# Odd slots turned inside out: the transposes of the exponentials go behind the other PE jobs of the slot

## The chip, the cores and the metric

The kernel runs on one core of one Trainium2 chip, in one launch. The metric is the time of the device in microseconds (us), over the whole program. PE is TensorE, DVE is VectorE, ACT is ScalarE; SP is the engine that issues most of the DMAs.

## The reference, cut to what matters

A small language-model tower: a token stage (embedding, attention with 4 heads, layernorms), then an attention with 16 heads whose scores get a contextual position term (CoPE), then routed experts. The change touches the second one alone. For each of 4 batches and 16 heads, with 1024 queries and 1024 keys and 64 numbers per head:

```
q, k, v = heads(x @ Wq), heads(x @ Wk), heads(x @ Wv)
sim  = q k^T * scale
G    = sigmoid(sim);  P = min(sum of G over the keys from here to the end, 63)
E    = q @ pos_emb;   w = P - floor(P)
sim  = sim + w * E[ceil(P)] + (1 - w) * E[floor(P)]
out  = softmax(sim) v;  rows = rows + out @ Wout + b_out
```

Only the last 160 keys (rows are held in reversed order, so they stand first) need the position term one by one, for P is at its limit for all others; the kernel builds that term out of hinge functions, with tables by PE and sums by DVE.

## The kernel before, in words

The stage is `cope_stage`. It works on pairs of heads, NPAIR = 32 of them (`pair`), and on T = 8 tiles of 128 queries in each. The program of every engine is the same list of slots `(i, t)`, with `i` from -2 to 32 and `t` from 0 to 7. In slot `(i, t)`, with `n = 8 i + t + 1`:

- PE first multiplies the scores of tile n (`scores`, L715, two heads `e`, into two PSUM tensors of 1024 columns). In even slots the products of the exponentials and the values follow (`products`, L742: a quarter of a pair, two query tiles). Then come the jobs that `turns(i, t)` lists. Each job fills one of three PSUM banks (`bank`, NB = 3), in rotation over the list of all jobs; `take` (L694) makes PE wait until ACT has read the job three places earlier.
- The jobs: four "T" jobs of tile 8 i + t (`turn_exps`, L728, each four transposes of `ex`), which need the exponentials that ACT wrote at the end of the slot before; and others, for this pair and for the two ahead: "q", "k", "kt" (L755, L778: projections), "gate" (L792, L795), "key" (L805), "V" (L769: values), "P" (L820, L823: sums of gates), "X" and "Y" (L840: hinge tables), "bc" (L852: reciprocals spread over partitions), "out" (L866: output projection). Y and four gates stand in slot 1, V and two outs in slot 3, P, V, P in slot 5, two k and two outs in slot 7.
- ACT copies the scores of tile n out of PSUM (`copy(n, e)`, L930), reads each bank of the slot's jobs (`turned_exps`, L922, for T; one line for each other kind), and ends the slot with the exponentials of tile n (`exps(n)`, L937), which need the maxima. At the end of slot 3 stands `class_rows` (L989), at the end of slot 6 `check` (L996, L998).
- DVE, for tile n, adds the position term to the first 160 columns (L1169) and takes the negated maximum (L1172), both in `maxima(n)`. Around it stand the hinge sums of the next pair (`hinge_slot`, L1140 and L1145; `first_hinge`, L1120 to L1131, in slot 7, which waits for the last X read), `classes` (L1157, slot 3), `recips` (L1178, slots 3 and 7, waiting for `exps` of the tile of that slot), `normalise` (L1183, slots 1 and 5) and `add_rows` (L1188, slots 0 and 4).

So the order is written out by hand: nothing is scheduled at run time, and each engine walks through its list in order. SP's DMAs wait on counts of filled banks (`number("k", ...)`, `number("V", ...)`, `number("out", ...)`). The count of a job is its place in the list, so a change of `turns` renumbers the jobs and changes which of the three banks each one takes.

In every slot before the change the T jobs stand first in PE's list, and ACT reads them first, in the odd slots with the second score copy between the second and the third of them.

Of the kernel before, what the change touches and what calls it, by code (L numbers as in the profile page):

```python
# [16 lines left out]
T = S // P  # L17
# [5 lines left out]
NPAIR = B * H2 // 2  # L23
# [525 lines left out]
def cope_stage(nc, keep, a, saved, turned):  # L549
# [3 lines left out]
    with ExitStack() as ctx:  # L553
# [53 lines left out]
        def turns(i, t):  # L607

            jobs = []
            if 0 <= i < NPAIR:  # L610
                jobs += [("T", i, 4 * t + x, "act") for x in range(4)]
            if t == 0:
                jobs += [("bc", i - 1, 1, "act"), ("q", i + 2, 0, "act"), ("q", i + 2, 1, "act"), ("kt", i + 2, 0, "act")]
            elif t == 1:
                for x in (0, 2, 4):
                    jobs += [("Y", i + 1, x, "act"), ("Y", i + 1, x + 1, "act")]
                    jobs += [("gate", i + 2, x, "act"), ("gate", i + 2, x + 1, "act")] if x < 4 else []
            elif t == 2:
                jobs += [("key", i + 2, h, "act") for h in range(2)]
            elif t == 3:  # L620
                jobs += [("V", i + 2, 0, "act")] + [("out", i - 1, x, "act") for x in (2, 3)]
            elif t == 4:
                jobs += [("bc", i, 0, "act")] + [("gate", i + 2, x, "act") for x in (4, 5)] + [("P", i + 2, x, "act") for x in (0, 1)]
            elif t == 5:
                jobs += [("P", i + 2, x, "act") for x in (2, 3)] + [("V", i + 2, 1, "act")] + [("P", i + 2, x, "act") for x in (4, 5)]
            elif t == 6:
                jobs += [("X", i + 2, x, "act") for x in range(6)]
            else:
                jobs += [("k", i + 2, h, "act") for h in range(2)] + [("out", i, x, "act") for x in (0, 1)]
            return [j for j in jobs if 0 <= j[1] < NPAIR]  # L630

        steps = range(-2, NPAIR + 1)
# [7 lines left out]
        def number(kind, pair, x, who="act"):  # L640
            return info[(kind, pair, x, who)][1]
# [260 lines left out]
        def _(act):  # L902
# [7 lines left out]
            def full(j):  # L910
                act.wait_ge(s_fa, info[j][1])
                return bank_of(j)

            def turned_exps(j):

                _, pair, x, _ = j
                t, e, h = x // 4, x // 2 % 2, x % 2
                w = full(j)
                quarter = QUARTERS * pair + t // 2
                if t % 2 == 0 and quarter:  # L920
                    act.wait_ge(s_pv, quarter)
                nc.scalar.activation(exT[:, e, 4 * h:4 * h + 4, t % 2 * P:(t % 2 + 1) * P],  # L922
                                     w[:, :].rearrange("p (k q) -> p k q", k=4), ACT.Copy).then_inc(s_ra, 1)

            def copy(n, e):

                act.wait_ge(s_S, 2 * n + e + 1)
                if n:
                    act.wait_ge(s_exp, 2 * (n - 1) + e + 1)
                nc.scalar.activation(sx[e][:, :], score[e][:, :], ACT.Copy).then_inc(s_cp, 1)  # L930
# [9 lines left out]
            def keys(j):  # L940

                _, pair, h, _ = j
                w, kp = full(j), k[pair % 2]
                bias = pmix[:, 2 * ENTRIES:2 * ENTRIES + 1]
                if h == 0:
                    nc.scalar.activation(kp[:, 0:TAIL], kg[:, :], ACT.Copy)
                    nc.scalar.activation(kp[:, TAIL:HB], w[:, TAIL:HB], ACT.Identity, bias=bias, scale=DH ** -0.5).then_inc(s_ra, 1)
                else:
                    nc.scalar.activation(kp[:, HB:S], w[:, :], ACT.Identity, bias=bias, scale=DH ** -0.5).then_inc(s_ra, 1)
# [97 lines left out]
            def other(j):  # L1047

                kind, pair, x, _ = j
                if kind == "q":  # L1050
                    nc.scalar.activation(q[pair % 3][:, x * HB:(x + 1) * HB], full(j)[:, :], ACT.Copy).then_inc(s_ra, 1)
                elif kind == "k":
                    keys(j)
                elif kind == "V":
                    values(j)
                elif kind == "kt":
                    tail_keys(j)
                elif kind == "gate":
                    gates(j)
                elif kind == "P":  # L1060
                    sums(j)
                elif kind in ("X", "Y"):
                    table(j)
                elif kind == "key":
                    key(j)
                elif kind == "out":
                    back(j)
                else:
                    spread(j)

            for i, t in slots:
                jobs = [j for j in turns(i, t) if j[3] == "act"]
                turned, others = [j for j in jobs if j[0] == "T"], [j for j in jobs if j[0] != "T"]
                n = i * T + t + 1
                more = 0 <= n < NPAIR * T
                if more:
                    copy(n, 0)
                if more and t % 2 == 0:
                    copy(n, 1)
                for j in turned[:2]:  # L1080
                    turned_exps(j)
                if more and t % 2:
                    copy(n, 1)
                for j in turned[2:]:
                    turned_exps(j)
                for j in others:
                    other(j)
                if more:
                    exps(n)
                if t == 3 and 0 <= i + 2 < NPAIR:  # L1090
                    class_rows(i + 2)
                if t == 6 and 0 <= i + 2 < NPAIR:
                    check(i + 2)

        @block.vector
        def _(dve):
# [64 lines left out]
            def maxima(n):  # L1161

                pair, t = divmod(n, T)
                if t == 0:
                    dve.wait_ge(s_f, pair + 1)
                for e in range(2):
                    dve.wait_ge(s_cp, 2 * n + e + 1)
                    tail = sx[e][:, 0:TAIL].rearrange("p (a r) -> p a r", r=PER)
                    nc.vector.tensor_tensor(tail, tail, f[pair % 2][:, :, e * T + t, :], ALU.add).then_inc(s_fsum, 1)  # L1169
                for e in range(2):  # L1170
                    dve.wait_ge(s_fsum, 2 * n + e + 1)
                    nc.vector.reduce_max(nmx[:, pair % 2, t, e:e + 1], sx[e][:, :], AX, negate=True).then_inc(s_max, 1)  # L1172

            def recips(pair, h):
                dve.wait_ge(s_exp, 2 * (T * pair + HALF_TILES * (h + 1)))
                if 2 * pair + h:
                    dve.wait_ge(s_ra, number("bc", pair if h else pair - 1, 0 if h else 1))
                nc.vector.reciprocal(rc[:, :, :], ssum[:, pair % 2, h * HALF_TILES:(h + 1) * HALF_TILES, :]).then_inc(s_rc, 1)  # L1178
# [12 lines left out]
            def hinge_slot(pair, m, part):  # L1191

                if not 0 <= pair < NPAIR:
                    return
                some = PORTIONS[m]
                if m == 0 and part == 0:
                    first_hinge(pair)
                    return
                here = 0 if m == 0 else (len(some) + 1) // 2
                for n in some[:here] if part == 0 else some[here:]:  # L1200
                    hinge(pair, n)

            for i, t in slots:
                pair, m = (i + 2, 0) if t == T - 1 else (i + 1, t + 1)
                hinge_slot(pair, m, 0)
                if t == 3 and 0 <= i + 2 < NPAIR:
                    classes(i + 2)
                if t == 3 and 0 <= i < NPAIR:
                    recips(i, 0)
                if t == 7 and 0 <= i < NPAIR:  # L1210
                    recips(i, 1)
                if t == 5 and 0 <= i < NPAIR:
                    normalise(i, 0)
                if t == 1 and 0 <= i - 1 < NPAIR:
                    normalise(i - 1, 1)
                n = i * T + t + 1
                if 0 <= n < NPAIR * T:
                    maxima(n)
                hinge_slot(pair, m, 1)
                if t == 0 and 0 <= i - 1 < NPAIR:  # L1220
                    if i == 1:
                        dve.wait_ge(s_saved, 16)
                    add_rows(i - 1, 0)
                if t == 4 and 0 <= i - 1 < NPAIR:
                    add_rows(i - 1, 1)
# [628 lines left out]
```

## Time and profile before

| what | value |
|---|---|
| median of 3 runs | 4875.12 us (4871.52 to 4875.7) |
| the profiled execution, its own time | 4871.31 us |
| its span, first to last instruction | 4869.7 us |
| mean granted TensorE clock | 0.92 of full |
| PE, DVE, ACT busy | 4028.7, 3183.6, 2795.5 us |
| first and last start of a T job (L728) | 672.9 and 4076.6 us |

Busy time is a share of the whole span; the stage of the change takes the middle of it, and before and behind it the other stages run with the same engines. In the rows below a slot begins where its score matmuls (L715) begin on PE. The timeline rows give start, length, engine, line, operation, tiles and count, and in square brackets how long the engine was idle ahead of it and who released it. The granted clock has two levels, 1.2 GHz (0.5) and 2.4 GHz (1.0), and a number in between is a mean over a stretch.

### The profile page before, as it was taken

To read this page: it belongs to the slowest core of one execution; us is meant where nothing else is said; L and a number is where in the kernel's file an instruction comes from. 1 tells how busy PE (TensorE), PEld (TensorE's weight loads), DVE (VectorE), ACT (ScalarE), POOL (GpSimd) and SP (SyncE) were. 2 spreads that over 40 slices of the span, in tenths; PEclk is the share of its full clock that TensorE was granted. 3 is DMA by queue.
4 is the path that set the end of the run, shared out by engine and by line. 5 is a ranking of instruction groups with operands and counts; after the bars stand their busy time and mean duration, and the time that the engine had idled before them with its cause. 6 is when DMAs were issued, how large, how long until landed. Compare 5 with 4: busy or idle time off the path is not lost. (4 is left out here: it accounts for less than half of the span.)

```text
span 4869.7 us, 60603 instructions
## 1 busy us (share of the span) xinstructions
PE 4028.7 (83%) x23754; PEld 2546.0 (52%) x23754; DVE 3183.6 (65%) x3474; ACT 2795.5 (57%) x4832; POOL 162.4 (3%) x180
## 2 busy tenths in 40 slices
PE   7998578888888888888888888888888886179992
PEld 3343345555555555555555555555555554146661
DVE  3667388778777878778778877778778884200002
ACT  3454256677767766677767766676767765011110
POOL 2000000000000000000000000000000000400005
PEclk9999789999999999999999999999999998589996
DMA  2000200000000000000000000000000000121113
GB/s 55 1 9 18 61 5 5 5 5 8 14 5 5 6 5 5 5 5 17 5 5 5 6 5 5 14 5 8 5 5 5 6 2 2 56 100 69 69 43 112
DMA packets 86713, 94.63 MB, mean 19 GB/s; under 512 B 20080, under 2 KB 75120, under 8 KB 86448
## 3 DMA queue, kind: packets, MB, share of 16 engines
q1 hardware_dynamic: 76592, 61.59, 4.1%
q0 software_dynamic: 9856, 29.37, 1.8%
q8 instruction: 183, 3.00, 0.3%
q14 instruction: 82, 0.67, 0.0%
HBM read 61.57 MB, written 29.36 MB: 19 GB/s over the span
## 5 line engine op out<-in xcount | busy, mean ns | idle before, releaser
L1140 DVE SCALAR_TENSOR_TENSOR tmp<-p,tab 128x2560 f32<-128x2560 f32 (+6 forms) x448 | 804.1, 1795 | 113.4 <-ACT tab L1029 108.6
L1145 DVE TENSOR_TENSOR f<-f,tmp 128x2560 f32<-128x2560 f32 (+6 forms) x448 | 806.8, 1801 | 15.4
L728 PE MATMUL bank<-ident,ex 128*128 128x128 f32 x4096 | 580.8, 283 | 239.4 <-ACT exT L922 173.9
L728 PEld LDWEIGHTS bank<-ident,ex 128*128 128x128 f32 x4096 | 443.4, 142 | 466.4 <-issue 256.1
L922 ACT ACTIVATE exT<-bank 128x512 f32<-128x512 f32 x1024 | 543.7, 608 | 113.9 <-PE bank L728 113.9
L1172 DVE TENSOR_REDUCE nmx<-sx 128x1 f32<-128x1024 f32 x512 | 598.4, 1210 | 0.0
L937 ACT ACTIVATE ex<-sx,nmx 128x1024 f32<-128x1024 f32 x512 | 582.5, 1144 | 19.2 <-DVE nmx L1172 18.4
L930 ACT ACTIVATE sx<-score 128x1024 f32<-128x1024 f32 x512 | 508.2, 1020 | 1.0
L715 PE MATMUL score<-k,q 64*128 64x512 f32 x2048 | 503.0, 606 | 0.0
L742 PE MATMUL pv<-exT,values 128*64 128x256 f32 x4096 | 470.3, 382 | 3.0 <-DVE prod L1183 3.0
L742 PEld LDWEIGHTS pv<-exT,values 128*64 128x64 f32 x4096 | 283.3, 137 | 228.5 <-issue 98.6
L1169 DVE TENSOR_TENSOR sx<-sx,f 128x160 f32<-128x160 f32 x512 | 150.4, 317 | 369.4 <-ACT sx L930 366.3
L840 PE MATMUL bank<-pmix,q 64*128 64x170 f32 x2048 | 272.8, 331 | 133.1 <-ACT tab L1029 77.6
L820 PE MATMUL bank<-upto,early 128*128 128x165 f32 x1024 | 258.9, 386 | 76.4 <-ACT exT L922 37.8
L1743 DVE COPY y<-py 128x512 f32<-128x512 f32 x32 | 22.1, 691 | 437.0 <-PE py L1714 437.0
L840 PEld LDWEIGHTS bank<-pmix,q 64*128 64x128 f32 x2048 | 189.8, 194 | 213.6 <-ACT tab L1029 92.7
L1009 ACT ACTIVATE p<-bank 128x495 f32<-128x495 f32 (+1 forms) x192 | 100.5, 581 | 332.0 <-PE bank L823 332.0
L1029 ACT ACTIVATE tab<-bank 128x510 f32<-128x510 f32 (+3 forms) x384 | 204.5, 561 | 146.4 <-PE bank L840 146.4
L715 PEld LDWEIGHTS score<-k,q 64*128 64x128 f32 x2048 | 185.5, 186 | 170.3 <-issue 167.8
L840 PE MATMUL bank<-pmix,qfast 64*128 64x170 f32 x2048 | 262.9, 319 | 0.0
L755 PE MATMUL bank<-hT,wqk 128*128 128x512 f32 x512 | 253.5, 641 | 4.3 <-issue 2.9
L820 PEld LDWEIGHTS bank<-upto,early 128*128 128x128 f32 x1024 | 187.7, 233 | 123.1 <-ACT late L977 63.5
(185 smaller groups left out, 5229.2 us busy)
## 6 DMA issues: line engine op xcount, KB each, us to landing
w<-in_L_ffn_w SPq DMA_DIRECT2D x16, 1024.0 KB, 11.2
x<-sorted_rows SPq DMA_DIRECT2D x8, 1024.0 KB, 6.3
sorted_results<-y POOLq DMA_DIRECT2D x8, 1024.0 KB, 11.2
turned_rows<-hT SPq DMA_DIRECT2D x4, 1024.0 KB, 4.3
saved_rows<-rows SPq DMA_DIRECT2D x1, 4096.0 KB, 14.1
hT<-turned_rows SPq DMA_DIRECT2D x4, 1024.0 KB, 5.4
wqk<-in_L_attn_Wq SPq DMA_DIRECT2D x32, 128.0 KB, 2.3
wqk<-in_L_attn_Wkv SPq DMA_DIRECT2D x32, 128.0 KB, 2.4
```

The source lines that it names most:

```text
L715: last = nc.tensor.matmul(score[e][:, h * HB:(h + 1) * HB], qp[at, t * P:(t + 1) * P], kp[at, h * HB:(h + 1) * HB], start=True, stop=True)
L728: last = nc.tensor.transpose(w[:, i * P:(i + 1) * P], ex[e][:, kt * P:(kt + 1) * P], ident[:, :])
L742: last = nc.tensor.matmul(pv[at, half], v[pair % 3][:, kt, at], exT[:, e, kt, :], start=(kt == 0), stop=(kt == T - 1))
L755: last = nc.tensor.matmul(w[:, :], wqk[:, 0 if kind == "q" else 1, c, :], hT[:, c, h * HB:(h + 1) * HB], start=(c == 0), stop=(c == KC - 1))
L820: nc.tensor.matmul(ws[e][:, i * WIDE:(i + 1) * WIDE], early[:, e, tile], upto[:, :], start=True, stop=False)
L840: last = nc.tensor.matmul(ws[e][:, i * NX:(i + 1) * NX], by[at, t * P:(t + 1) * P], pmix[at, c * ENTRIES + first:c * ENTRIES + first + NX] ...
L922: nc.scalar.activation(exT[:, e, 4 * h:4 * h + 4, t % 2 * P:(t % 2 + 1) * P], w[:, :].rearrange("p (k q) -> p k q", k=4), ACT.Copy).then_i ...
L930: nc.scalar.activation(sx[e][:, :], score[e][:, :], ACT.Copy).then_inc(s_cp, 1)
L937: nc.scalar.activation(ex[e][:, :], sx[e][:, :], ACT.Exp, bias=nmx[:, pair % 2, t, e:e + 1], accum_out=ssum[:, pair % 2, t, e:e + 1]).then ...
L1140: chain.link(nc.vector.scalar_tensor_tensor(line.rearrange("p (c r) -> p c r", r=PER), p2s[pair % 2][:, a0:a1, :, :].rearrange("p a t r -> ...
L1145: last = nc.vector.tensor_tensor(part, part, line, ALU.add)
L1172: nc.vector.reduce_max(nmx[:, pair % 2, t, e:e + 1], sx[e][:, :], AX, negate=True).then_inc(s_max, 1)
```

## The change

In odd slots the T jobs stand behind the slot's other jobs in `turns`, and so on PE; in even slots they stay first. ACT copies both heads' scores at the start of every slot and then reads the banks in just the order of `turns`. On DVE `recips` goes from ahead of `maxima` to behind it.

```diff
         def turns(i, t):
             jobs = []
-            if 0 <= i < NPAIR:
-                jobs += [("T", i, 4 * t + x, "act") for x in range(4)]
             if t == 0:
...
             else:
                 jobs += [("k", i + 2, h, "act") for h in range(2)] + [("out", i, x, "act") for x in (0, 1)]
+            turned = [("T", i, 4 * t + x, "act") for x in range(4)]
+            jobs = jobs + turned if t % 2 else turned + jobs
             return [j for j in jobs if 0 <= j[1] < NPAIR]
...
             for i, t in slots:
-                jobs = [j for j in turns(i, t) if j[3] == "act"]
-                turned, others = [j for j in jobs if j[0] == "T"], [j for j in jobs if j[0] != "T"]
                 n = i * T + t + 1
                 more = 0 <= n < NPAIR * T
-                if more:
-                    copy(n, 0)
-                if more and t % 2 == 0:
-                    copy(n, 1)
-                for j in turned[:2]:
-                    turned_exps(j)
-                if more and t % 2:
-                    copy(n, 1)
-                for j in turned[2:]:
-                    turned_exps(j)
-                for j in others:
-                    other(j)
+                for e in range(2 if more else 0):
+                    copy(n, e)
+                for j in turns(i, t):
+                    turned_exps(j) if j[0] == "T" else other(j)
                 if more:
                     exps(n)
...
                 if t == 3 and 0 <= i + 2 < NPAIR:
                     classes(i + 2)
-                if t == 3 and 0 <= i < NPAIR:
-                    recips(i, 0)
-                if t == 7 and 0 <= i < NPAIR:
-                    recips(i, 1)
                 if t == 5 and 0 <= i < NPAIR:
                     normalise(i, 0)
...
                 if 0 <= n < NPAIR * T:
                     maxima(n)
+                if t == 3 and 0 <= i < NPAIR:
+                    recips(i, 0)
+                if t == 7 and 0 <= i < NPAIR:
+                    recips(i, 1)
                 hinge_slot(pair, m, 1)
```

## Rows read from the trace of the kernel before

**Rows 1.** The page: busy time by engine, and the granted clock in 40 slices.
```profile
PE 4028.7 (83%) x23754; PEld 2546.0 (52%) x23754; DVE 3183.6 (65%) x3474; ACT 2795.5 (57%) x4832; POOL 162.4 (3%) x180
PEclk9999789999999999999999999999999998589996
```

**Rows 2.** L946 (slot 7, once a pair) from 660 us: first and last start.
```profile
L946 ACT ACTIVATE k<-kgate x31: 332/336/337, 665.6 to 3941.5; 128x160 f32<-128x160 f32 x31
```

**Rows 3.** Busy us by stretch; granted clock fourth from the end: one pair's slots 0 to 7.
```profile
2306.41:2319.12 12.71, 12.71 (x86) 7.56 (x85) 12.08 (x9) 8.38 (x14) 0.00 (x0) 1.00 0.07 22
2319.12:2336.13 17.01, 14.54 (x98) 9.50 (x99) 10.06 (x8) 11.47 (x22) 0.00 (x0) 0.90 0.00 1
2336.13:2345.43 9.30, 9.30 (x68) 5.07 (x64) 8.13 (x7) 7.54 (x13) 0.00 (x0) 1.00 0.01 2
2345.43:2354.12 8.69, 7.84 (x50) 5.61 (x48) 8.59 (x9) 7.83 (x13) 0.00 (x0) 1.00 0.00 0
2354.12:2369.38 15.26, 13.90 (x102) 8.74 (x102) 15.09 (x11) 10.65 (x16) 0.00 (x0) 1.00 0.03 10
2369.38:2386.90 17.52, 14.67 (x84) 11.07 (x84) 14.88 (x15) 9.06 (x15) 0.00 (x0) 0.81 0.01 1
2386.90:2402.40 15.50, 12.78 (x125) 9.38 (x125) 4.78 (x8) 10.88 (x20) 0.00 (x0) 1.00 0.00 0
2402.40:2415.06 12.66, 9.41 (x44) 5.31 (x41) 10.91 (x14) 10.97 (x22) 0.00 (x0) 1.00 0.04 10
```

**Rows 4.** The same view: slots 1, 5 and 7 of the pair before it.
```profile
2208.89:2224.35 15.46, 13.21 (x98) 8.12 (x99) 10.63 (x8) 11.42 (x22) 0.00 (x0) 1.00 0.01 2
2257.59:2276.72 19.13, 16.29 (x85) 12.53 (x84) 14.89 (x15) 9.05 (x15) 0.00 (x0) 0.73 0.00 0
2292.20:2306.41 14.21, 10.94 (x45) 6.16 (x41) 12.22 (x14) 11.00 (x22) 0.00 (x0) 0.88 0.03 10
```

**Rows 5.** Timeline of PE in slots 3, 5 and 7.
```profile
2350.44 2.02 PE L769 MATMUL bank<-wv,hT 128*128 128x128 f32 x16
...
2376.54 0.80 PE L820 MATMUL bank<-upto,early 128*128 128x165 f32 x4 [1.26 <-ACT exT L922]
...
2384.85 0.73 PE L820 MATMUL bank<-upto,early 128*128 128x165 f32 x4
...
2386.90 1.94 PE L715 MATMUL score<-k,q 64*128 64x512 f32 x8
...
2409.30 0.63 PE L728 MATMUL bank<-ident,ex 128*128 128x128 f32 x4 [2.40 <-ACT exT L922]
```

**Rows 6.** Timeline of ACT from slot 7's start: exponentials, `check`, copy, T reads.
```profile
2403.81 1.17 ACT L937 ACTIVATE ex<-sx,nmx 128x1024 f32<-128x1024 f32 x1
...
2406.07 1.15 ACT L996 ACTIVATE late<-p 128x512 f32<-128x512 f32 x1
...
2407.67 1.00 ACT L930 ACTIVATE sx<-score 128x1024 f32<-128x1024 f32 x1
2408.57 1.08 ACT L922 ACTIVATE exT<-bank 128x512 f32<-128x512 f32 x2
```

**Rows 7.** Timeline of PE in slot 1: Y tables and gates at the full clock.
```profile
2330.98 0.56 PE L840 MATMUL bank<-pmix,q 64*128 64x170 f32 x4 [0.22 <-ACT early L974]
...
2332.79 2.08 PE L792 MATMUL bank<-q,kgate 64*96 64x512 f32 x4
2334.90 0.56 PE L840 MATMUL bank<-pmix,q 64*128 64x170 f32 x4
...
2336.13 1.91 PE L715 MATMUL score<-k,q 64*128 64x512 f32 x8
```

**Rows 8.** Timeline of DVE in slot 7: `first_hinge` begins, and the maxima.
```profile
2403.98 0.85 DVE L1120 TENSOR_TENSOR tmp<-p,most 128x384 f32<-128x384 f32 x1 [7.41 <-ACT tab L1029]
...
2412.24 2.34 DVE L1172 TENSOR_REDUCE nmx<-sx 128x1 f32<-128x1024 f32 x2
```

## The prediction

> **What bounds the kernel now.** I read the page first, then the table of stretches slot by slot for one pair, then the timelines of PE, ACT and DVE side by side. PE is busy for 83% of the span, DVE for 65%, and the granted clock is a little under full nearly everywhere [rows 1]. One pair takes (3941.5 - 665.6) / 30 = 109.2 us, thirty times in a row [rows 2]. The two pairs behind those hold no work for pairs ahead; they and the other stages are left as they are in the sum.
>
> The slots of one pair [rows 3] are of two kinds. In slots 0 and 2 PE is busy for the whole slot. In slot 4 it waits 1.4 us and in slot 6 2.7 us for banks, at full clock. In the odd slots it waits 17.01 - 14.54 = 2.5, 0.85, 2.85 and 3.25 us, and in two of them the granted clock falls (0.90 and 0.81). The pair ahead shows the same slots with the falls placed otherwise: 1.00, 0.73 and 0.88 in slots 1, 5 and 7 [rows 4]. So the means of both are 16.2 us for slot 1, 18.3 for slot 5 and 13.4 for slot 7. With 12.7, 9.3, 8.7, 15.3 and 15.5 for the others the sum is 109.4, which is the 109.2 of rows 2 within 0.2.
>
> Why PE waits there: in an odd slot the list goes from the scores straight to the four T jobs, with no products between. The last T job needs a bank that ACT has not read yet, since ACT is still at the exponentials of the slot before and at the score copies. The job behind the T jobs waits again, 1.26 us in slot 5, and in slot 7 the fourth T job waits 2.40 us [rows 5]. Neither ACT (76.8 us of the 108.7, the eight rows added) nor DVE (84.5) fills the pair [rows 3]. PE's path bounds it, by way of short hand-offs with ACT.
>
> **The change, slot by slot.** No instruction is added or removed. The even slots keep their order on PE and on ACT, so I leave them at 12.7, 9.3, 15.3 and 15.5. The durations on ACT that I use: both exponentials 2.26 (2406.07 - 2403.81), `check` 1.60, one score copy 0.90 in a row of others, a T read 0.5 behind another and some 0.6 alone, `check` being in slot 6 only [rows 6]. A bank read that PE waits for costs the 0.6 of the read and about 0.15 for the signal, which I take from the starts in the two timelines.
>
> Slot 3: PE's work is 7.84, ACT's 7.83 [rows 3]. V and the outs now run while ACT is at its exponentials and copies. The T banks are then the ones of V and out, which ACT reads 4.8 to 6.4 us into the slot, and PE arrives at 5.6. I take 7.8, a gain of 0.9.
>
> Slot 1: PE's work at full clock is at most the 13.2 of the pair with clock 1.00 [rows 4]. Ten Y and gate jobs run through three banks. PE reaches the fourth of them 1.9 + 1.8 + 1.0 = 4.7 us into the slot (scores from 2386.90 on are 1.9 [rows 5], three Y tiles 2332.79 - 2330.98 = 1.8, a gate 1.05 [rows 7]). ACT reads the first at 0.8 + 2.26 + 1.8 = 4.9 and is done at 5.5. That is a wait of 0.9; later ones are 0.1 to 0.2, and part of these lies in the 13.2. I take 14.1 against 16.2: gain 2.1.
>
> Slot 5: at full clock the work is scores 1.9, P of two tiles 2386.90 - 2384.85 = 2.05, P of three tiles half as much again, 3.1, V 1.9 (2.02 less what overlaps the next), T 2.1 [rows 5]: 11.05. The banks that P, V and P need are those of gates and sums which ACT has read before its exponentials. The T jobs find theirs read at the pace of ACT, 0.45 more in all. I take 11.5 against 18.3: gain 6.8. Of this 2.4 is waiting, and 4.4 is the low clock. This is the largest term and hangs on the clock.
>
> Slot 7: here ACT sets the pace. From the slot's start it goes through the last X read (1.4), the exponentials (2.26), `check` (1.6) and, now ahead of all bank reads, both copies (1.8): 7.1 us. Then two k and two outs, 2.4, and four T reads, 2.1: 11.6. PE's last T job ends 0.6 before that read, so 11.0 against 13.4: gain 2.4.
>
> The gains are 0.9 + 2.1 + 6.8 + 2.4 = 12.2 us a pair. From that I take 1.0 back, because slot 7 keeps a wait of about 1.6 us in the middle (out's bank, which is k's), and the wait of 2.40 there was followed by a low clock in one pair of two, at 14.21 - 12.66 = 1.55. That leaves 11.2, so a pair takes 98.0.
>
> **Bounds.** If no low clock is left, 12.2 or with smaller hand-offs 12.7 a pair. If all of it stays, see the first rival. The score copies moved ahead cost PE nothing that rows show in slots 1, 3 and 5, since only T reads stood between them; they bring the second maximum's input 1 us earlier. `recips` waited for ACT's exponentials in front of `maxima`. Now it stands behind `maxima` and ahead of the second hinge part; behind it in DVE's queue is only that. Its reader is the "bc" job, first in line behind the T jobs of the next slot, some 5 us later. The most it can give is the few tenths that `maxima` comes earlier, in two slots, and the most it can cost is its own 0.2 us; I take 0. SP waits on filled banks of "k", "V" and "out", which now fill earlier, so its weight loads start no later.
>
> **DVE as the next bound.** In slot 7 `first_hinge` starts 1.6 us into the slot, and the maxima end at 2414.6, 12.2 into it, the first of them at 11.0 [rows 8]. ACT wants the first at 11.6. So DVE is late by nothing, with 0.6 to spare. In slots 3 and 4 DVE has 8.6 + 15.1 us of work in what becomes 23.1 [rows 3]; it starts slot 3 with some lag, and by my walk the first maximum of slot 3 comes 6.6 us into the slot and is wanted at 8.5. In the pair as a whole 84.5 us of work (87 with the links between) stand against 98.
>
> **Sum.** 30 pairs x 11.2 = 336 us. The profiled execution took 4871.3 us, 1.6 more than its span of 4869.7, and 3.8 less than the median of 4875.1. 4871.3 - 336 = 4535, and I forecast 4535 us.
>
> **Rivals.**
>
> *The clock stays low (15%).* The falls follow stretches with short waits, and the new odd slots are not free of these. They are spread over more jobs. All that remains low would cost what it costs now: busy 14.67 and 16.29 less 11.1 in slot 5, 4.4 on average, and 1.3 and 1.55 in one pair of two for slots 1 and 7, 5.8 together. Then a pair gains 12.2 - 5.8 = 6.4, in all 192, time 4679; with half of it 4600. For it: the falls come with no single wait longer than 2.4 us. Against it: slot 6 waits 2.7 us in three parts at 1.00 [rows 3], and slot 1's remaining waits are shorter.
> The Trainium skill ("TensorE: Matmul & The Clock Gate", section "A second HAM failure mode: psum-queue depth-cycling") says that PE which cycles through PSUM banks and idles a little between groups of matmuls can swing between its two clock levels. By that rule the changed slots, with more bank hand-offs among ten Y and gate jobs, would keep the low clock, and the time would be that of this rival; slot 6 in this trace, whose X jobs cycle through banks just so at clock 1.00, speaks against it.
>
> *DVE takes over (8%).* If its lag from slot 1 on is 2 us more than in my walk, the maxima of slots 3 and 7 come late and a pair loses some 2 to 3 of its gain: 30 x 8.5 = 255, time 4616. For it: 15.09 of 15.26 us busy in slot 4. Against it: 7.41 us idle ahead of `first_hinge` [rows 8].
>
> *The order was of no account (3%).* If ACT's reads were the bound in the odd slots, another order of the same reads would give the same time, 4871. ACT's 11.5, 7.8, 9.1 and 11.0 us in slots of 17.0, 8.7, 17.5 and 12.7 speak against it, except in slot 3.
>
> *Slower: lock-step (4%).* ACT now takes the banks strictly in PE's order and behind both copies. With three banks each job could then wait for the read of the one three places before. The odd slots have 38 jobs a pair (16 T, 10 Y and gates, 3 V and outs, 5 P and V, 4 k and outs). With 0.6 of read exposed on each that is 22.8 us against the 12.2 gained: 10.6 more a pair, 4871 + 318 = 5189. It decides from 0.32 us a job. My walk finds 3.5 us exposed over all 38, 0.1 each. For it: the X jobs of slot 6, where PE waits 2.7 us over six jobs, 0.45 each, though there each job has two ACT instructions to wait for.
>
> **How the numbers follow.** The forecast has 70%, its own range 4490 (12.7 a pair) to 4585 (9.5). The range of 8 in 10 must take in half of the clock rival and the DVE rival: 4490 to 4655. A change of less than 0.2% (about 10 us) can't be told from none here. Faster 0.93 (forecast, clock, DVE), same 0.03, slower 0.04.
>
> **What would show it.** Right: the period of L946 is near 98 us; the table by slot reads near 14.1, 7.8, 11.5 and 11.0 in the odd slots and unchanged in the even ones; the clock of slot 5 is 1.00; PE's waits for L922's reads ahead of T and of P are gone; DVE's idle time ahead of L1169 shrinks most. Wrong: clock below 0.9 in slot 5 (first rival); ACT's exponentials waiting for L1172 by more than a few us over the run (DVE); or PE waits of 0.3 us and more ahead of most jobs in slots 1 and 5 (lock-step).

## The result and the profile after

The changed kernel takes 4513.7 us in the median (4513.0 to 4531.4), against 4875.3 before: a ratio of 0.927, with a 95% interval of 0.9246 to 0.9292. The forecast was 4535, within 4490 to 4655. The profiled execution took 4513.0 us with a span of 4511.3, so 358.4 us less span than before.

The row that answers to [rows 2] gives the period, as (last start - first start) / 30:

```profile
L946 ACT ACTIVATE k<-kgate x31: 330/332/337, 661.8 to 3575.7; 128x160 f32<-128x160 f32 x31
```

A pair takes 97.1 us where it took 109.2, and 30 x 12.1 = 362 us. The stages ahead ended 3.8 us earlier in this execution, and what lies behind the last of these starts took 7.4 us longer (4511.3 - 3575.7 = 935.6 against 928.2 before). 362.0 + 3.8 - 7.4 = 358.4.

The table of stretches for slots 0 to 7 of one pair answers to [rows 3] (us, busy time of PE, PEld, DVE, ACT and POOL, then the granted clock, DMA share, GB/s):

```profile
2319.10:2331.81 12.71, 12.71 (x85) 7.54 (x84) 12.64 (x11) 8.53 (x15) 0.00 (x0) 1.00 0.01 2
2331.81:2345.77 13.96, 12.95 (x97) 8.16 (x97) 13.38 (x10) 11.38 (x23) 0.00 (x0) 1.00 0.00 0
2345.77:2355.15 9.38, 9.38 (x65) 5.09 (x64) 8.87 (x7) 7.55 (x13) 0.00 (x0) 1.00 0.01 2
2355.15:2362.68 7.53, 7.53 (x51) 5.69 (x49) 7.42 (x8) 7.41 (x13) 0.00 (x0) 1.00 0.06 17
2362.68:2377.98 15.30, 13.89 (x102) 8.74 (x102) 15.13 (x12) 10.80 (x17) 0.00 (x0) 1.00 0.00 1
2377.98:2389.43 11.45, 11.38 (x85) 8.53 (x83) 11.28 (x12) 9.05 (x16) 0.00 (x0) 1.00 0.01 1
2389.43:2404.97 15.54, 12.81 (x122) 9.41 (x123) 7.75 (x12) 10.88 (x20) 0.00 (x0) 1.00 0.01 2
2404.97:2415.84 10.87, 9.36 (x45) 5.32 (x41) 9.12 (x11) 10.49 (x22) 0.00 (x0) 1.00 0.13 36
```

PE is busy for the whole of slot 3 and all but 0.07 us of slot 5 now, and the granted clock is full in every slot of this pair. What PE still waits for in the odd slots are two hand-offs, in its timeline for slots 1 and 7:

```profile
2337.33 1.10 PE L792 MATMUL bank<-q,kgate 64*96 64x512 f32 x2 [0.95 <-ACT tab L1029]
...
2316.14 1.13 PE L866 MATMUL bank<-wout,prod 128*128 128x256 f32 x4 [1.51 <-ACT k L947]
```

These are the gate that waits for the first Y read (0.95; the forecast had 0.9) and the out that waits for k's read (1.51; 1.6).

One pair can mislead where the clock falls in some pairs only. So here are means over 28 pairs (1 to 28), worked out from the starts of the score matmuls in each trace, with the time at the low clock added up over the eight slots. The rows below the first two are the experiments of the next section. The table is the base of all that follows:

| kernel | slot 0 | 1 | 2 | 3 | 4 | 5 | 6 | 7 | pair | low clock in a pair |
|---|---|---|---|---|---|---|---|---|---|---|
| before | 12.71 | 16.40 | 9.31 | 8.69 | 15.25 | 18.12 | 15.49 | 13.24 | 109.2 | 11.6 |
| after | 12.71 | 14.38 | 9.38 | 7.52 | 15.30 | 11.45 | 15.54 | 10.87 | 97.2 | 1.0 |
| late_slot5 | 12.71 | 16.18 | 9.31 | 8.69 | 15.25 | 11.44 | 15.54 | 13.87 | 103.0 | 4.0 |
| late_slots17 | 12.71 | 14.46 | 9.38 | 8.69 | 15.25 | 15.87 | 15.49 | 10.88 | 102.7 | 4.3 |
| late_slot3 | 12.71 | 16.51 | 9.31 | 7.52 | 15.41 | 15.67 | 15.49 | 13.46 | 106.1 | 6.8 |
| filler2 | 12.71 | 17.56 | 9.31 | 8.68 | 15.26 | 16.71 | 15.49 | 12.66 | 108.4 | 1.7 |
| filler_slot0 | 14.43 | 15.92 | 9.31 | 8.69 | 15.25 | 18.05 | 15.49 | 13.17 | 110.3 | 10.1 |
| copies_first | 12.71 | 15.84 | 9.31 | 9.60 | 15.25 | 18.86 | 15.49 | 15.58 | 112.6 | 16.2 |
| recips_first | 12.71 | 14.53 | 9.38 | 7.52 | 15.30 | 11.45 | 15.54 | 10.87 | 97.3 | 1.3 |
| copy_behind | 12.71 | 14.27 | 9.38 | 7.52 | 15.31 | 11.45 | 15.54 | 10.61 | 96.8 | 0.7 |
| gates_first | 12.71 | 14.44 | 9.38 | 7.52 | 13.64 | 11.44 | 15.54 | 10.88 | 95.6 | 1.1 |
| all_three | 12.71 | 14.08 | 9.38 | 7.52 | 13.63 | 11.44 | 15.54 | 9.09 | 93.4 | 0.2 |

### The profile page after: what moved, and what is told of

Read it like the earlier page. It is cut to its first block and busy times, and to the rows that moved or that the text cites. A ratio compares the mean times of both kernels' runs of the same rounds, so it can differ in the third digit from the quotient of the medians.

```text
span 4511.3 us, 60604 instructions
## 1 busy us (share of the span) xinstructions
PE 3866.1 (86%) x23754; PEld 2437.8 (54%) x23754; DVE 3181.4 (71%) x3474; ACT 2775.2 (62%) x4832; POOL 162.9 (4%) x180
## 5 line engine op out<-in xcount | busy, mean ns | idle before, releaser
L922 ACT ACTIVATE exT<-bank 128x512 f32<-128x512 f32 x1024 | 535.8, 607 | 134.1 <-PE bank L728 134.0
L937 ACT ACTIVATE ex<-sx,nmx 128x1024 f32<-128x1024 f32 x512 | 585.7, 1156 | 19.4 <-DVE nmx L1162 18.6
L728 PE MATMUL bank<-ident,ex 128*128 128x128 f32 x4096 | 543.1, 279 | 49.9 <-ACT exT L922 28.2
L930 ACT ACTIVATE sx<-score 128x1024 f32<-128x1024 f32 x512 | 494.2, 1021 | 2.3 <-PE score L715 1.3
L840 PE MATMUL bank<-pmix,q 64*128 64x170 f32 x2048 | 263.7, 325 | 92.0 <-ACT tab L1029 78.6
L1718 ACT ACTIVATE hT<-ph 128x512 f32<-128x512 f32 x128 | 76.4, 597 | 299.0 <-PE ph L1695 299.0
L840 PE MATMUL bank<-pmix,qfast 64*128 64x170 f32 x2048 | 252.6, 312 | 0.0
L755 PE MATMUL bank<-hT,wqk 128*128 128x512 f32 x512 | 242.6, 617 | 4.7 <-issue 2.9
L820 PE MATMUL bank<-upto,early 128*128 128x165 f32 x1024 | 212.3, 330 | 38.5 <-ACT late L977 37.0
L305 ACT ACTIVATE probs<-score,nmx 128x1024 f32<-128x1024 f32 x128 | 142.4, 1113 | 165.4 <-DVE nmx L208 165.4
L1695 PE MATMUL ph<-xT,w 128*128 128x512 f32 x512 | 223.9, 598 | 6.6 <-DVE xT L1728 6.6
```

The costliest lines, as they stand in the source:

```text
L728: last = nc.tensor.transpose(w[:, i * P:(i + 1) * P], ex[e][:, kt * P:(kt + 1) * P], ident[:, :])
L755: last = nc.tensor.matmul(w[:, :], wqk[:, 0 if kind == "q" else 1, c, :], hT[:, c, h * HB:(h + 1) * HB], start=(c == 0), stop=(c == KC - 1))
L840: last = nc.tensor.matmul(ws[e][:, i * NX:(i + 1) * NX], by[at, t * P:(t + 1) * P], pmix[at, c * ENTRIES + first:c * ENTRIES + first + NX] ...
L937: nc.scalar.activation(ex[e][:, :], sx[e][:, :], ACT.Exp, bias=nmx[:, pair % 2, t, e:e + 1], accum_out=ssum[:, pair % 2, t, e:e + 1]).then ...
L1695: last = nc.tensor.matmul(ph[j % 3][:, :], w1[i][:, c, f * P:(f + 1) * P], xT[:, c, h * HB:(h + 1) * HB], start=(c == 0), stop=(c == KC - 1))
```

## The experiments

**One slot at a time.** Three kernels put the T jobs behind the others in some odd slots only; the other slots keep the order of before on PE and on ACT. The edit of the changed kernel, with {SLOTS} standing for (5,), (1, 7) or (3,):

```diff
-            jobs = jobs + turned if t % 2 else turned + jobs
+            jobs = jobs + turned if t in {SLOTS} else turned + jobs
...
-                for e in range(2 if more else 0):
-                    copy(n, e)
-                for j in turns(i, t):
+                jobs = turns(i, t)
+                split = 2 if t % 2 and t not in {SLOTS} and jobs and jobs[0][0] == "T" else 0
+                if more:
+                    copy(n, 0)
+                if more and not split:
+                    copy(n, 1)
+                for x, j in enumerate(jobs):
+                    if more and split and x == split:
+                        copy(n, 1)
                     turned_exps(j) if j[0] == "T" else other(j)
```

> The changed kernel with the T jobs behind the others in slot 5 alone; slots 1, 3 and 7 have PE's and ACT's order of before. My theory: slot 5's gain is its own, 2.4 us of waits and 4.4 of low clock, 6.8 a pair, 204 us over 30 pairs, so about 4671 (4655 to 4690), clock 1.00 in slot 5. Rival, the clock is owed to the stage as a whole and stays low in slot 5 as long as the other odd slots wait: only the 2.4, 72 us, 4803.

Measured: 4686.9 us, ratio 0.9626 (0.9610 to 0.9642), so 186 us faster than its runs of before. Slot 5 went from 18.1 to 11.44 and has the clock at 1.00 while slots 1 and 7 still wait:

```profile
1968.15:1979.60 11.45, 11.38 (x85) 8.54 (x83) 11.28 (x12) 9.05 (x16) 0.00 (x0) 1.00 0.01 2
```

The rival (4803) falls. 204 was expected; slot 7, though untouched, rose from 13.24 to 13.87 with more low clock (2.4 us a pair where it was 1.3).

> The T jobs behind the others in slots 1 and 7 alone. My theory: 2.1 and 2.4 less a small rest, 4.0 to 4.5 a pair, 120 to 135 us, so 4740 to 4755, and slot 5 keeps 17.5 to 19 us and its low clock. Rival, a saving in one slot is given back in the next because ACT or DVE paces the pair: under 60 us, above 4815.

Measured: 4690.4 us, ratio 0.9634 (0.9618 to 0.9650), 182 us faster, more than expected. Slots 1 and 7 gave 1.9 and 2.4, as expected. But slot 5, with its order untouched, fell from 18.1 to 15.9. That part of the expectation missed.

> The T jobs behind the others in slot 3 alone. My theory: 0.9 to 1.2 us a pair, 27 to 35 us, so 4840 to 4848, the clock elsewhere as before. Rival, ACT and DVE bound slot 3 (7.8 us of ACT's work in 8.7), so nothing comes of it: 4870 to 4880. If slots 3, 5 and 1 with 7 add up to the whole 362 us within 30, the slots are independent.

Measured: 4778.2 us, ratio 0.9808 (0.9792 to 0.9825), 94 us faster, three times what was expected. Slot 3 gave 1.17 of it. Slot 5, again with the order of before, gave 2.45. Here are two slots 5 of this kernel, in successive pairs:

```profile
1898.59:1913.04 14.45, 11.60 (x84) 8.48 (x84) 14.24 (x13) 9.06 (x15) 0.00 (x0) 1.00 0.01 1
2001.62:2019.16 17.54, 14.70 (x85) 11.14 (x84) 15.80 (x15) 9.05 (x15) 0.00 (x0) 0.81 0.01 1
```

They hold the same instructions and the same 2.85 us of PE waiting. One has clock 1.00 and takes 14.45 us, the other 0.81 and 17.54. Up to four pairs in a row came out as the first and the next one or two as the second; in late_slots17 the two kinds alternate over long stretches. In the kernel before all 28 were like the second or longer. So a slot with such waits may lose the clock, but need not. The three kernels add up to 186 + 182 + 94 = 462 us where the whole change gives 362: part of slot 5's low clock is counted in each.

**More work in place of waiting.** The kernel before, with idempotent extra work:

```diff
-                        last = nc.tensor.matmul(score[e][:, h * HB:(h + 1) * HB], ...)
+                        for again in range(3 if e and n > 0 and (n - 1) % T in (1, 5, 7) else 1):
+                            last = nc.tensor.matmul(score[e][:, h * HB:(h + 1) * HB], ...)
```

> The kernel before, its order untouched, with the score matmuls of the second head issued three times instead of once in slots 1, 5 and 7: 1.9 us more of PE work in each, in place of waiting. The scores are the same. Theory, the clock falls because PE waits there: the low clock goes (5.8 us a pair, 174 us) and the filler costs some 0.5 us a slot where it delays the first T read, 45 us, so the kernel with more work is faster, about 4745 (4720 to 4790). Rival, the low clock follows the kind of work, not the waits: it stays and the time rises to 4915 or more.

Measured: 4858.0 us, ratio 0.9966 (0.9957 to 0.9976). With more work it is 15 us faster than before; the expected size, 4745, missed. The direction is that of the theory: the low clock fell from 11.6 to 1.7 us a pair, where the rival had it stay. What is left is in slot 5, in 7 of the 28 pairs, although the wait of 1.3 us stands there in all of them. In slots 1 and 5 of one pair the clock is full, and PE waits 1.3 us in each where it waited 2.5 and 2.85:

```profile
1987.80:2005.35 17.55, 16.26 (x106) 9.72 (x106) 10.66 (x8) 11.53 (x22) 0.00 (x0) 1.00 0.00 1
...
2038.60:2054.52 15.92, 14.65 (x93) 10.09 (x92) 13.87 (x14) 9.19 (x15) 0.00 (x0) 1.00 0.00 1
```

What missed was the price of the filler. I took 1.9 us a slot. The timeline of the next kernel, where slot 0 has four repeated matmuls behind the eight usual ones, shows 0.43 us for each:

```profile
1994.01 3.70 PE L716 MATMUL score<-k,q 64*128 64x512 f32 x12
```

The eight usual ones come in pairs, one of each head, 64 rows each: their starts are 0.007 us apart within a pair and 0.42 to 0.53 from one pair to the next, so that all eight take 1.9 us. The repeats are for one head only, and they too start 0.43 us apart. The filler was thus 8 x 0.43 = 3.4 us a slot, of which 2.1 showed in slot 1 (17.56 against 15.45 at full clock), 1.5 in slot 5 (15.92 against 14.45) and nothing in slot 7. So the filler cost 3.6 us a pair, and the clock gave back 4.4: 5.2 that the low clock cost before (18.12 - 14.45, 16.40 - 15.45 and 13.24 - 12.66 in slots 5, 1 and 7), less the 0.8 that slot 5 still lost (16.71 - 15.92).

> The kernel before, with the score matmuls of the second head issued twice instead of once in slot 0 alone, 0.96 us more of PE work a pair in a slot where PE never waits. The waits of slots 1, 5 and 7 are as before. Late_slot3 left slot 5's order alone, yet its mean went from 18.1 to 15.7 us, with 2.7 instead of 8.2 us at the low clock. Theory, how much of the low clock a waiting slot gets depends on when in time it comes, and the period of 109.2 us happened to bring slot 5 into it in every pair: with a period moved by 1 us low clock in slot 5 changes by over 2 us in either direction, most likely down, so that the kernel with more work is faster than before, 4800 to 4870. Rival, the low clock hangs on the slot's own work and waits: slot 5 stays at 18.1 and the time rises by 29 us to about 4902.

The same edit with `range(2 if ... (n - 1) % T == 0 else 1)`. Measured: 4910.1 us, ratio 1.0077 (1.0061 to 1.0094), slower. Slot 5 stayed at 18.05, and slot 0 rose by 1.72 (four unpaired matmuls). My theory falls in this form: moving the period by 1.1 us (109.2 to 110.3) left slot 5 with 7.9 of its 8.2 us at the low clock. That identical slots 5 come out both ways in late_slot3 still stands; what decides between them was not found. With the plain repeat in slot 0, which fills no wait, the time rises, and with the repeats in the waiting slots it falls. So it is the place of the added work that counts, and what sets those slots apart is that PE waits in them.

**ACT's copies alone.** The kernel before with both copies first in the odd slots, PE's order untouched:

```diff
-                if more and t % 2 == 0:
+                if more:
                     copy(n, 1)
                 for j in turned[:2]:
                     turned_exps(j)
-                if more and t % 2:
-                    copy(n, 1)
```

> The kernel before with both score copies ahead of the T reads in the odd slots, PE's order untouched. By the bank waits: the Y and P jobs of slots 1 and 5 wait for the third T read, which ends at the same moment, so 0 there; V in slot 3 and k in slot 7 come after a fourth T job that waits 0.9 us longer, 1.8 a pair, 54 us slower, about 4927. The low clock can move this by some 50 us either way through the period, as in late_slot3. Rival: the copy's place is all the gain in slot 7, then it is faster.

Measured: 4973.7 us, ratio 1.0208 (1.0191 to 1.0225), 102 us slower. The expectation was 4927. Slot 3 rose by the 0.9 expected. Slot 7 rose by 2.3, not 0.9: its waits grew by the 0.9 (13.57 at the shortest, against 12.66 before), and the clock fell in it more often. Slot 5, where nothing was expected, rose by 0.7 with 10.2 us at the low clock where it had 8.2. So the waits are 1.8 of the 3.4 us a pair, and the rest came with the clock. This is one such slot 7:

```profile
2115.09:2131.49 16.40, 12.22 (x44) 6.59 (x40) 14.61 (x15) 11.10 (x22) 0.00 (x0) 0.79 0.03 8
```

So this part of the change, by itself, costs 2%. Behind the new order the reads that stand behind the copies are needed later, and the place of the second copy is worth only a few tenths of a us a pair (copy_behind, below).

**`recips` alone.** The changed kernel with `recips` back ahead of `maxima`.

> The changed kernel with recips back ahead of maxima in slots 3 and 7. My theory: it is worth nothing, 4514 within 10 us, since the exponentials it waits for are long written when DVE gets there. Rival: DVE has little slack in slots 3 and 7 at the shorter period, so a wait ahead of the maxima passes on to ACT: 0.3 us or more a pair, over 4523.

Measured: 4515.2 us (4508.5 to 4526.5), ratio to before 0.9261 (0.9246 to 0.9277), where the changed kernel has 0.9269. No difference; the slots agree but for slot 1, where low clock comes and goes.

**The second copy behind the first read.** The changed kernel, slots 1 and 7:

```diff
-                for e in range(2 if more else 0):
-                    copy(n, e)
-                for j in turns(i, t):
+                jobs = turns(i, t)
+                behind = 1 if t in (1, 7) and len(jobs) > 1 else 0
+                if more:
+                    copy(n, 0)
+                for x, j in enumerate(jobs):
+                    if more and x == behind:
+                        copy(n, 1)
                     turned_exps(j) if j[0] == "T" else other(j)
+                if more and not jobs:
+                    copy(n, 1)
```

> The changed kernel with the second score copy behind the first bank read in slots 1 and 7. Slot 1's remaining wait of 0.95 us is for the first Y read, which then comes 0.9 earlier: slot 1 from 14.0 to 13.1. Slot 7 is paced by ACT, whose work is the same, so 10.9 within 0.2. About 27 us, 4487. Rival: slot 1 is given back by DVE, whose input comes later: 4514.

Measured: 4502.8 us, ratio 0.9238 (0.9223 to 0.9253), 11 us below the changed kernel and not 27. The two intervals overlap, but the slots tell them apart: slot 7 is 0.26 shorter, 8 us over 30 pairs. The first wait of slot 1 went, and came back one job later, at the Y job behind the gates, since ACT is at the copy then:

```profile
2339.46 0.56 PE L840 MATMUL bank<-pmix,q 64*128 64x170 f32 x4 [0.86 <-ACT early L974]
```

Slot 1 at full clock is 13.95, as in the changed kernel; its mean moved by 0.1 with the low clock in it. The expectation for slot 1 missed: it counted one bank and not the next.

**Short waits elsewhere.** The changed kernel with slot 4 in another order:

```diff
             jobs = jobs + turned if t % 2 else turned + jobs
+            if t == 4:
+                gs = [j for j in jobs if j[0] == "gate"]
+                jobs = gs + turned + [j for j in jobs if j[0] in ("bc", "P")]
```

> The changed kernel with the order of slot 4 changed: the two gates, then the four T jobs, then bc and the two P jobs. If short bank waits are what is left on PE's path, as the theory has it, slot 4 loses its waits of 0.72 (T behind the score copies) and 0.69 (P behind the gates' read) and gets back some 0.4 at the end: 15.3 to 14.4, 27 us, about 4487. Rival, the same as with the second copy behind the first read: a wait that goes comes back one job later, under 10 us.

Measured: 4470.3 us, ratio to before 0.9172 (0.9157 to 0.9188), 43 us below the changed kernel. Slot 4 has no wait left, where 0.4 was expected to stay:

```profile
1860.40:1874.04 13.64, 13.64 (x102) 8.79 (x102) 13.47 (x12) 10.62 (x17) 0.00 (x0) 1.00 0.00 1
```

The last one takes both edits together and moves `check`:

```diff
+                pending = t == 0 and 0 <= i + 1 < NPAIR
...
+                    if pending and j[0] == "q":
+                        check(i + 1)
+                        pending = False
...
+                if pending:
+                    check(i + 1)
...
-                if t == 6 and 0 <= i + 2 < NPAIR:
-                    check(i + 2)
```

> The changed kernel with slot 4 as in gates_first, the second score copy behind the first bank read in slots 1 and 7, and ACT's check moved from the end of slot 6 to slot 0 of the next pair, ahead of the first q read, where ACT waits 1.3 and 1.1 us for PE. Slot 7 is paced by ACT (11.6 us from its start to its exponentials, 1.6 of it check), so it should fall from 10.9 to 9.3 and slot 0 stay at 12.7, unless the maxima hold ACT, which come 11.0 us into slot 7 at the earliest: this would cost up to 1 us in slot 0. Slot 4 gives 0.9 and slot 1 some 0.3. In all 2.0 to 2.8 a pair, 60 to 84 us: 4430 to 4455. Rival, DVE (87 us of work and links in 97) takes over: 4480 or more.

Measured: 4408.2 us, ratio to before 0.9041 (0.9026 to 0.9056), 106 us below the changed kernel and better than the best expected. Slots 7 and 0 of one pair:

```profile
1879.47:1888.56 9.09, 9.09 (x44) 5.37 (x40) 7.37 (x8) 8.89 (x18) 0.00 (x0) 1.00 0.15 43
1888.56:1901.28 12.72, 12.72 (x86) 7.55 (x85) 12.62 (x14) 10.08 (x19) 0.00 (x0) 1.00 0.01 1
```

Slot 7 has lost its 1.5 us wait and slot 0 has not grown: `check` fits into ACT's wait for the q projections. ACT now waits for the maxima, as its row in the list of waits over the whole program says:

```profile
ACT ex L940 <- DVE nmx L1175: 53.5, 35, 5.6
```

That was 18.6 us in the changed kernel. Some 34 of the 53.5 us are 29 waits of up to 1.2 us, one in each pair, where the changed kernel has none. They do not reach PE: slot 0 is still busy from end to end.

## Why the prediction was right, and where it missed

*Slot by slot.* The gains were forecast at 2.1, 0.9, 6.8 and 2.4 in slots 1, 3, 5 and 7. The means give 2.02, 1.17, 6.67 and 2.37. The even slots, taken as unchanged, moved by 0.17 in all. The walk from bank to bank gave 12.2 a pair, and 12.05 was measured. With one slot changed at a time, each of the four gave about its own gain (6.68 in slot 5, 1.9 and 2.4 in slots 1 and 7, 1.17 in slot 3). Slot 5's is not all its own, though: its order was untouched in late_slots17 and late_slot3, and it gained 2.3 and 2.5 there, all of it low clock. In slot 3 the extra 0.3 is PE's own work, which I took as 7.84: four T jobs in a row take 2.06 us, and broken by a wait they took 1.76 + 0.63.

*The step that failed: the deduction of 1.0 us for low clock in slot 7.* I reasoned that a 1.6 us wait stays there and that the clock fell behind such a wait in one pair of two. By its own rows that was 1.55 in every other pair, 0.8 and not 1.0. The wait stayed, at 1.51, and the clock is full in slot 7 in all 28 pairs of the changed kernel. The time at the low clock that is left, 1.0 us a pair, is in slot 1, in 8 of the 28 pairs, and costs 0.4 (14.38 - 13.96). The term should have been 0.4 for slot 1 and nothing for slot 7. Without the deduction the sum is 4871 - 366 = 4505.

*The split of slot 5's term was off.* I had 2.4 for the waits and 4.4 for the clock. The pairs of late_slot3 and late_slots17 with full clock show slot 5 with the old order at 14.45. So the waits cost 14.45 - 11.45 = 3.0 and the low clock 18.12 - 14.45 = 3.7. The two errors cancel. Over the pair, with 15.45, 14.45 and 12.66 for slots 1, 5 and 7 at full clock, the old order takes 104.0 us: 5.2 of the 12.05 are the clock, 7.3 the waits, less 0.4 of low clock that remains.

*The end of the stage was left at zero and lost some.* What lies behind the last start of L946 took 7.4 us longer. 6.4 of it are in the last two pairs, which took 148.4 us from the first scores of pair 30 to the last out, where they took 142.0. In pair 30, slot 3, PE's first T job waits for the exponentials, and these wait on ACT for the maxima of DVE; the T jobs behind it wait once more, for the bank of an out that ACT, late by then, reads behind both copies:

```profile
3611.45 1.15 ACT L937 ACTIVATE ex<-sx,nmx 128x1024 f32<-128x1024 f32 x1 [3.38 <-DVE nmx L1162]
...
3612.74 0.65 PE L728 MATMUL bank<-ident,ex 128*128 128x128 f32 x4 [1.54 <-ACT ex L937]
...
3616.27 2.79 PE L728 MATMUL bank<-ident,ex 128*128 128x128 f32 x12 [2.88 <-ACT more_rows L1037]
```

That slot takes 11.7 us where it took 7.4. DVE works without a gap from `first_hinge` at 3570.2 to these maxima at 3610.2. So this is the DVE rival, in the one pair where PE has no work for pairs ahead and DVE still has the hinge sums of the next. The order of slot 3 is not the cause: late_slots17, which has the old one there, shows the same wait of ACT (3.40) and 12.07 us for that slot. What it shares with the changed kernel is a shorter slot 1 in that pair, 11.8 us for 13.3. The rest is the clock: in the last two pairs PE has 20.5 us at the low clock where it had 6.8, and is busy for 123.8 us where it was 120.4.

*The clock rival* asked for the low clock to outlive the waits. It fell from 11.6 to 1.0 us a pair, and filler2 shows 1.7 with the waits cut and the order kept. The rule of the Trainium skill behind it ("TensorE: Matmul & The Clock Gate", section "A second HAM failure mode: psum-queue depth-cycling") says of another kernel, in bf16, that PE cycling through PSUM banks with short idles between groups swings between its clock levels. The kernel before did swing: its slots 5 had 2.85 us of such idles and 0.81 or less. The changed kernel cycles through the same three banks, with 0.95 or 1.51 us of waits, and holds 1.00 but for slot 1 in 8 of the 28 pairs. So the trace agrees with the rule for the old order and gives no sign of it for slot 6, where 2.7 us in three parts stay at 1.00.

*DVE* did not take over in the 30 pairs, only behind them, as told above. Its wait for the score copies ahead of the position term (L1169 before, L1159 after) shrank from 366.3 to 102.3 us, the most of its waits, as forecast, and it is now busy for nearly all of several slots (13.38 of 13.96, 15.13 of 15.30, 11.28 of 11.45). Over the whole program ACT waits 18.6 us for the maxima, against 18.4. *Lock-step* did not come either: in slots 1 and 5 of the pairs one job waits 0.95 us and no other as much as 0.3. PE's wait for L922's reads ahead of the T jobs fell from 173.9 to 28.2 us, and ahead of the P jobs from 37.8 to none. *That the order was of no account* fell with everything else.

## What to carry to other kernels

Where an engine waits in order for a consumer that is known to be busy at the start of each step, put the jobs whose banks are already free first and the ones that depend on the last step behind them; the place of one wait is worked out bank by bank, for as many jobs as there are banks behind it, or it comes back one job later (copy_behind). Of two moves in two engines that go together, one can be a loss by itself: the copies alone cost 2%. The last steps of a pipeline need a look of their own, for there the balance of the engines is another. Read the granted clock slot by slot over many pairs before a term is put on a wait, since in slot 5 the waits cost 3.0 us and the low clock that went with them another 3.7.

## What the runs showed of the hardware

Identical slots, with 2.85 us of PE waits in three parts, ran at clock 1.00 in 14.45 us or at 0.81 in 17.5, in one and the same execution. Filling most of the waits with repeated work brought the time at the low clock from 11.6 to 1.7 us a pair and made the kernel 0.3% faster (0.9966), where the same kind of repeat in a slot without waits made it 0.8% slower. What decides, for a slot that does wait, is open; shifting the period by 1.1 us did not free slot 5 from the low clock.

The score matmuls of the two heads, 64 rows each, start in pairs 0.007 us apart, and eight of them take 1.9 us. Four more of one head alone take 1.72, 0.43 each, as much as each pair: here a 64-row matmul without a partner from the other head cost as much as two with one.
